# Loading the eight experts' last tiles into registers ahead of the experts' loops

### What does this kernel compute?

```python
# t: tokens after attention (18432 x 64); n = layernorm(t)
probs = softmax(n @ router_w.T)                 # 8 experts
topk_probs, topk_idx = top_k(probs, 2)          # normalized to sum 1 -> gates
h = silu(n @ w1[e].T) * (n @ w3[e].T)           # 682 hidden columns
y = h @ w2[e].T
out = t + sum over the two chosen e of gate * y
```

### Which lines change?

Each of the five engines reads all eight bounds into eight registers before its first expert's loop, and each loop takes its bound from there. On SyncE the loads stand after the padding rows have been issued and before the waits for padding and scattered rows; on TensorE and ScalarE before the first tile; on VectorE after the first tile's metadata is kept; on GpSimd before the first adds. The body of the loops is unchanged.

```diff
--- before.py
+++ after.py
@@ -339,12 +339,13 @@
                 at = sp.value_load(padrow_i[0:1, e:e + 1], min_val=e * REGION, max_val=e * REGION + TOKENS)
                 sp.dma_start(rows_dram[bass.ds(at, SLOTS), :].rearrange("(c p) r -> p c r", p=P),
                              pad_sb[:]).then_inc(s_pad, 16)
+            ends = [sp.value_load(ends_i[0:1, e:e + 1], min_val=e + 1, max_val=MAX_TILES) for e in range(E)]
             sp.wait_ge(s_pad, 16 * E)
             for k in range(2):
                 sp.wait_ge(s_scat[k], 16 * TILES)
             start = 0
             for e in range(E):
-                end = sp.value_load(ends_i[0:1, e:e + 1], min_val=e + 1, max_val=MAX_TILES)
+                end = ends[e]
                 with sp.Fori(start, end) as n:
                     row0 = nc.s_assert_within((n - start) * SLOTS + e * REGION, e * REGION, e * REGION + TOKENS,
                                               skip_runtime_bounds_check_because="an expert's tiles hold at most all tokens")
@@ -571,11 +572,13 @@
                     mm = pe.transpose(ps_yt[c], y_t[:, c * P:(c + 1) * P], ident[0:C, 0:C])
                 mm.then_inc(s_yt, 1)
 
+            pe.wait_ge(s_tile, 2)
+            ends = [pe.value_load(ends_i[0:1, e:e + 1], min_val=e + 1, max_val=MAX_TILES) for e in range(E)]
             pe.wait_ge(we_in, 32)
             turn_rows(0)
             start = 0
             for e in range(E):
-                end = pe.value_load(ends_i[0:1, e:e + 1], min_val=e + 1, max_val=MAX_TILES)
+                end = ends[e]
                 with pe.Fori(start, end) as n:
 
                     for c in range(CHUNKS):
@@ -692,10 +695,12 @@
                 act.wait_ge(s_x2, n + 2)
                 act.activation(xs[:], ps_x, ACT.Copy).then_inc(s_xs, 1)
 
+            act.wait_ge(s_tile, 2)
+            ends = [act.value_load(ends_i[0:1, e:e + 1], min_val=e + 1, max_val=MAX_TILES) for e in range(E)]
             copy_rows(0)
             start = 0
             for e in range(E):
-                end = act.value_load(ends_i[0:1, e:e + 1], min_val=e + 1, max_val=MAX_TILES)
+                end = ends[e]
                 with act.Fori(start, end) as n:
                     for c in range(CHUNKS):
                         act.wait_ge(s_h, n * CHUNKS + (c + 1))
@@ -1031,9 +1036,10 @@
 
             keep_meta(0)
             dve.wait_ge(s_tile, 2)
+            ends = [dve.value_load(ends_i[0:1, e:e + 1], min_val=e + 1, max_val=MAX_TILES) for e in range(E)]
             start = 0
             for e in range(E):
-                end = dve.value_load(ends_i[0:1, e:e + 1], min_val=e + 1, max_val=MAX_TILES)
+                end = ends[e]
                 with dve.Fori(start, end) as n:
                     for c in range(CHUNKS):
                         dve.wait_ge(s_silu, n * CHUNKS + (c + 1))
@@ -1140,12 +1146,13 @@
 
             pool.wait_ge(s_tout, 16 * GROUPS)
             pool.wait_ge(s_dummy, 16)
+            pool.wait_ge(s_tile, 2)
+            ends = [pool.value_load(ends_i[0:1, e:e + 1], min_val=e + 1, max_val=MAX_TILES) for e in range(E)]
             add_rows(0)
             add_rows(1)
-            pool.wait_ge(s_tile, 2)
             start = 0
             for e in range(E):
-                end = pool.value_load(ends_i[0:1, e:e + 1], min_val=e + 1, max_val=MAX_TILES)
+                end = ends[e]
                 for c in range(SUB):
                     pool.wait_ge(s_added[c], start * 16 + 32)
                 hold(pool)
```

### Where does the old version spend its time?

One profiled execution on the slowest core, in us unless ns is written; L12 is line 12 of the kernel. 1 busy time (PEld: TensorE's weight loads), 2 busy tenths in 40 slices (PEclk: granted clock), 3 DMA queues, 4 the chain that ended last, 5 costly groups with the idle time before them and its releaser, 6 DMA issues.

```text
span 708.6 us, 20404 instructions
## 1 busy us (share of the span) xinstructions
PE 589.9 (83%) x5361; PEld 364.1 (51%) x5361; DVE 495.1 (70%) x1654; ACT 411.1 (58%) x934; POOL 448.9 (63%) x416
## 2 busy tenths in 40 slices
PE   2898888888888889720699999999999999999991
PEld 0466566566555556520355555555555555555550
DVE  3567889988988887741267767677677676767672
ACT  1567867887867777520255555555556455555551
POOL 1111677777777776677376677766666667676676
PEclk9799999999999999855699999999999999999996
DMA  9500001000000100012234334343443434434332
GB/s 338 235 10 8 25 25 34 27 26 25 25 24 27 32 25 27 25 31 71 42 39 49 43 42 49 38 49 37 49 44 40 48 37 49 47 39 49 39 47 15
DMA packets 84050, 34.20 MB, mean 48 GB/s; under 512 B 80430, under 2 KB 80942, under 8 KB 83502
## 3 DMA queue, kind: packets, MB, share of 16 engines
q0 software_dynamic: 27504, 10.10, 14.9%
q1 hardware_dynamic: 56510, 23.68, 13.1%
HBM read 20.21 MB, written 13.34 MB: 47 GB/s over the span
## 4 chain that ended last, share of the span: by engine, by line
PE 53%; issue 13%; ACT 11%; DMA 9%; POOL 7%; DVE 2%; POOLq 1%; DVEq 1%; ACTq 0%; SPq 0%
PE bank L547 15%; DMA out<-y_out,token 8%; PE bank L561 8%; PE bank L401 4%; PE bank L413 4%; POOL out L1138 4%; PE bank L391 4%; PE bank L484 3%; PE bank L491 3%; PE bank L503 3%; ACT k_bd L668 3%; ACT pt L618 2%; POOL expert_rows L1073 2%; ACT xn L611 2%; PE bank L529 2%
## 5 line engine op out<-in xcount | busy, mean ns | idle before, releaser
L1138 POOL DMA_INDIRECT out<-y_out,token x159 | 246.9, 1553 | 120.1 <-DVE y_out L1024 63.7
L547 PE MATMUL bank<-xs,w_sb 64*128 64x384 f32 x510 | 182.3, 499 | 14.1 <-DVE y_out L1024 11.6
L548 PE MATMUL bank<-xs,w_sb 64*128 64x384 f32 x510 | 182.8, 500 | 0.0
L1073 POOL DMA_INDIRECT expert_rows<-rows,slot_u x144 | 143.9, 999 | 56.4 <-issue 36.5
L1042 DVE TENSOR_TENSOR hid<-gate_h,bank 128x384 f32<-128x384 f32 x255 | 139.9, 553 | 38.3 <-ACT gate_h L704 23.4
L704 ACT ACTIVATE gate_h<-bank 128x384 f32<-128x384 f32 x255 | 125.3, 492 | 69.2 <-PE bank L548 68.6
L547 PEld LDWEIGHTS bank<-xs,w_sb 64*128 64x128 f32 x510 | 91.2, 188 | 98.7 <-issue 55.1
L561 PE MATMUL bank<-hid,w_sb 128*64 128x384 f32 x612 | 110.0, 494 | 0.2 <-DVE hid L1042 0.2
L548 PEld LDWEIGHTS bank<-xs,w_sb 64*128 64x128 f32 x510 | 91.2, 188 | 0.0
L713 ACT ACTIVATE y_odd<-bank 64x384 f32<-64x384 f32 x51 | 24.9, 488 | 85.2 <-PE bank L561 85.2
L1022 DVE COPY token<-meta 128x2 uint16 x156 | 28.6, 184 | 63.8 <-DMA out<-y_out,token 63.3
(11 more groups left out here) (124 smaller groups left out, 966.4 us busy)
## 6 DMA issues: line engine op xcount, KB each, us to landing
xin<-expert_rows SPq DMA_DIRECT2D x51, 99.0 KB
xin<-expert_rows SPq DMA_DIRECT2D x51, 96.0 KB
w_sb<-w SPq DMA_DIRECT2D x1, 3072.0 KB, 22.0
out<-y_out,token POOLq DMA_INDIRECT x159, 3.1
out<-res_all SPq DMA_DIRECT2D x18, 128.0 KB, 2.0
expert_rows<-rows,slot_u POOLq DMA_INDIRECT x144, 2.2
x_all<-x_win SPq DMA_DIRECT2D x1, 1664.0 KB, 8.5
res_all<-x_res SPq DMA_DIRECT2D x1, 1664.0 KB, 12.0
```

The lines of the kernel that those rows point to most:

```text
L547: pe.matmul(ps_h[c % RING], w13_sb[0:C, e, c, :], xs[0:C, :], start=True, stop=True)
L548: pe.matmul(ps_g[c % RING], w13_sb[C:2 * C, e, c, :], xs[C:2 * C, :], start=True, stop=True).then_inc(s_h, 1)
L1073: pool.indirect_dma_start(rows_dram, bass.IndirectOffsetOnAxis(ap=slot_u[:, spar, i // 2, i % 2:i % 2 + 1], axis=0), rows[:, spar, i // 2, ...
L1138: pool.indirect_dma_start(out, bass.IndirectOffsetOnAxis(ap=token[:, c:c + 1], axis=0), y_out[:, c, :], None, compute_op=ALU.add).then_inc ...
```

### What were the times without the change?

| quantity | value |
|---|---|
| median of 3 runs | 707.39 us (707.14 to 711.03) |
| profiled execution | 710.46 us, span 708.6 us |
| TensorE matmul busy | 589.9 us, 83% of the span |
| VectorE, GpSimd, ScalarE busy | 495.1, 448.9, 411.1 us |
| attention and routing stage | to about 317 us; TensorE is idle for 25.3 us until 342.66 us, waiting for the first tile of rows |
| experts' stage | 342.66 us to the end; 51 tiles |
| matmuls of the hidden products, L547 and L548 | 510 of each, mean 499 and 500 ns |

### Faster or slower?

Change in run time: -0.32%.

| | before | after |
|---|---|---|
| median of 42 runs each | 708.43 us (705.63 to 712.78) | 706.21 us (704.19 to 709.67) |
| ratio after to before | | 0.9968, 95% interval 0.9957 to 0.9978 |
| span of the profiled execution | 708.6 us | 704.9 us |
| TensorE matmul busy | 589.9 us | 588.2 us |

The ratio is worth 2.3 us of 708.43, with an interval of 1.6 to 3.0 us. The two profiled spans differ by 3.7 us, but 2.5 us of that arise before anything that the change touches: the padding rows are issued at 319.95 us after and at 322.46 us before. In this execution of the kernel before, the granted clock of TensorE was 0.74 from 20 to 40 us, and in that of the kernel after it was 1.00; TensorE's busy time already differs by more than in the whole span there (252.8 against 250.3 us in the first 320 us). So the stages are compared here each from its own start.

A forecast was written before the change was run, and what follows sets the result against it. The prediction took TensorE to set the pace in the experts' stage: 707.4 us less 1.7 for its idle edges less 0.2 for SyncE's load gives 705.5 us, 8 times in 10 between 703.8 and 708.0.

The forecast's parts named there:

- TensorE's idle time at the seven edges is its own load of the bound, and it goes: Experts' stage, seven edges between experts: TensorE's idle time of about 0.23 us each is its bound's load and disappears.
- The term of 1.7 us: Seven edges between experts: TensorE's idle time, about 0.23 us each, 1.7 us in all, taken out by the change.
- The load itself is about as long as the idle time, 0.23 us: At each expert's edge: the idle time of about 0.23 us was taken for one load of the bound into a register.
- ScalarE's and VectorE's loads at the edge are covered by TensorE's gap, GpSimd's by its wait for the adds: At experts' edges: ScalarE's and VectorE's loads shrink TensorE's gap, adding no second one; GpSimd's hides behind its wait for adds.
- The stall for late output blocks after an edge stays and moves with the edge: After the edges: TensorE's 10.3 us lost to late output rows stays, coming earlier by as much as the new expert's first tile.
- SyncE saves one load of some 0.2 us before the first tile's transfer: Stage start: SyncE's loads fit between padding rows and first tile's transfer; one load after the wait goes, some 0.2 us.
- VectorE's seven additional loads take 1.6 us and fit into its 3.83 us of idle time: Before VectorE's first product of the stage: 3.83 us idle with one load; seven more at 0.23 us take 1.6 us.
- The way to slower that the prediction named: VectorE's loads take up to 1.1 us each; seven more exceed its idle time by about 4 us, ending near 709.5 us.

### Why was the prediction right, and where its terms were off?

The forecast was 705.5 us from 707.4 us, a gain of 1.9 us or 0.27%; measured were 706.21 us and a gain of 0.32% (0.22% to 0.43%). It was right in the direction, the size and the main reason, but three of its terms had the wrong size, and that one of them cost nothing was luck.

- *TensorE's idle time at the seven edges is its own load of the bound, and it goes.* Right, and this is the main cause of the gain: with only TensorE's loads moved ahead, and every other engine's left at the edges, the kernel takes 0.9966 of the time before (0.9946 to 0.9986), as the whole change does within the uncertainty, and the seven edge tiles' excess over ordinary ones falls from 2.30 us to 0.32 us. With only TensorE's loads put back the excess is 2.28 us again. The term of 1.7 us measured 1.9 us in the changed kernel (2.30 to 0.41 us).
- *The load itself is about as long as the idle time, 0.23 us.* Too small. A second load at each edge lengthened most edge tiles by 0.64 to 0.68 us, and eight loads on SyncE filled 4.5 to 4.7 us of a wait, 0.56 to 0.59 us each. So only a part of each load was visible as idle time; that products handed over earlier covered the rest is the likely reason, but not shown. The sum came out right because it was taken from the idle time and not from the price of a load. The Trainium skill, page "DMA: Bandwidth & Descriptors", section "Latency and other measured facts", lists about 600 ns as the floor of a `tensor_load`. If the load of a bound is one, the runs here agree roughly, with 0.56 to 0.59 us just under that floor and about 0.65 us just over it.
- *ScalarE's and VectorE's loads at the edge are covered by TensorE's gap, GpSimd's by its wait for the adds.* Right that they cost nothing, and they are covered without TensorE's gap too: with that gap gone and the other engines' loads still at the edges, ScalarE's idle time before the first SiLU at an edge was 0.43 us against 0.36 us without a load, and no idle time of TensorE at an edge was left that the trace puts down to a load.
- *The stall for late output blocks after an edge stays and moves with the edge.* Right that it stays: it is 11.6 us before, 11.7 us after, and 11.7 us with the edges 4.8 us longer in sum; in the three other kernels it was 10.4, 11.1 and 11.8 us.
- *SyncE saves one load of some 0.2 us before the first tile's transfer.* The term was mis-sized: the transfer starts 0.56 us sooner after the last scattered row. It was 2.66 us after it in all three kernels with SyncE's loads ahead and 3.22 or 3.23 us in all three without, and the first rows were turned 5.53 to 5.75 us after it against 5.99 to 6.27 us, so it is not given back. In the times alone this part does not stand out: with every engine but TensorE ahead the ratio is 0.9986, and its interval reaches 1.0002.
- *VectorE's seven additional loads take 1.6 us and fit into its 3.83 us of idle time.* Wrong in both figures: from its copy of the first metadata to its first product it was 5.49 us with the eight loads and 3.99 us with one, so they overran by 1.5 us. The way to slower that the prediction named assumed that such an overrun falls on the end of the kernel. It did not: the kernel keeps four pairs of banks between TensorE's products and VectorE, and TensorE's idle time within the first tile was 0.78 us with the overrun and 0.77 us before. The prediction did not count on these banks, so here it was lucky. With VectorE's loads moved into an earlier wait, its first product was back at 4.0 us, and TensorE's first tile was not shorter (8.31 us against 8.00 us), with the same 0.78 us of idle time.

What stays open is small. In the changed kernel's trace four tiles of one expert take 6.59 or 6.60 us instead of 6.49 us. The same four do so in all three kernels in which SyncE, ScalarE, VectorE and GpSimd load ahead, and in none of the three in which they load at the edges. They cost 0.4 us. In them TensorE begins to turn the output block 0.23 or 0.24 us after its last hidden product begins, against 0.12 to 0.16 us in ordinary tiles. VectorE pauses for ScalarE after two products of such a tile instead of three, and the turning waits for its third. Why the pauses fall so in these kernels is not shown. The profiled execution of the changed kernel is 0.91 us shorter than the one before from the first turning of rows to the last of output blocks; the one with TensorE's loads alone moved is 2.03 us shorter. As these are single executions, and the first tile alone takes from 7.69 to 8.32 us in such executions, this does not show that the other four engines' loads cost anything beyond these 0.4 us.

### What carries over to other kernels?

Here a register load between two loops took the engine that sets the pace a good half microsecond, of which 0.23 to 0.27 us showed as idle time; so look for idle time at the loop's edge that waits for nothing, count the edges, and price the change by that idle time rather than by the length of the load. Move the load on the pacing engine first: the loads of the engines that wait for it anyway were free here. Where loads are gathered, put them into a wait that is longer than all of them together; here they took 0.56 to 0.67 us each.

### What did the runs show of the hardware that was not expected?

A load of one value into a register takes about the same on two quite different engines: 0.56 to 0.59 us on SyncE and about 0.65 us on TensorE; on VectorE at most 0.67 us, if eight of them fill the 5.3 us ahead of its first product.

TensorE's return to full clock after a long idle time is not at a fixed place in the work. After about 25 us without products the first tile took 7.69, 7.74, 8.00, 8.31 and 8.32 us in profiled executions of five kernels, with the same products; the mean granted clock of these stretches was 0.61, 0.61, 0.59, 0.57 and 0.56. The three longest are the kernels in which the other engines load ahead, but nothing in these traces ties this to the loads: TensorE's idle time within the tile is 0.77 or 0.78 us in all five. In the sixth kernel, with nothing loaded ahead and TensorE's load made twice, the clock was 0.56 as well and the products kept TensorE busy for 7.58 us, against 6.91 to 7.55 us in the five. So a difference of 0.3 us in the first tile of one profile is no evidence on the change. The Trainium skill, page "TensorE: Matmul & The Clock Gate", section "What's actually happening", has the clock at half while the engine is idle and at full once it has been busy; the rows here agree, with 0.50 before the tile and 1.00 in the next.
